# Attention and ternary FFN block on one core: the second weight mean on TensorE, sixteen rounding pieces on GpSimd, a reordered tile, x in four parts

## The chip, the core and the metric

The kernel runs on one core of one Trainium2 chip. The core has four computing engines, each with its own queue of instructions worked off in order: TensorE (PE, matrix products and transposes), VectorE (DVE), ScalarE (ACT) and GpSimd (POOL). SyncE (SP) issues the transfers between device memory and the core's on-chip memory. The engines wait for one another by semaphores. PEld is TensorE's loading of weights, which overlaps its products. The metric is the device time of one execution in microseconds (us), as the median of several runs.

## What is computed

x has 4 x 2048 rows of 512. It is normalised by row, goes through a linear attention and, on the same normalised rows, through a feed-forward network with ternary weights; the product of the two is added to x.

```python
xn = _layernorm(x, axis=-1)
# attention: 16 heads of 32, 64 random features
qkv = jnp.einsum('bnh,oh->bno', x, w_qkv)
# _feature_map(x, rf) = exp(x @ rf.T / sqrt(64) - norm(x)), of q and of k
kv = jnp.einsum('bhnf,bhnd->bhfd', k_prime, v)
normalizer = jnp.einsum('bhnf,bhf->bhn', q_prime, k_prime.sum(axis=2))
out = jnp.einsum('bhnf,bhfd->bhnd', q_prime, kv) / (normalizer[..., None] + 1e-06)
s = jnp.einsum('bnh,oh->bno', out, w_out) + b_out
# ternary weights: gamma is a mean over the whole matrix
gamma = jnp.mean(jnp.abs(W)) + EPS
Wq = jnp.sign(W / gamma) * jnp.minimum(jnp.round(jnp.abs(W / gamma)), 1.0)
h = layernorm(gelu(jnp.einsum('btd,hd->bth', x, absmean(W_fc))), ln_w, ln_b)
g = _silu(jnp.einsum('bth,dh->btd', h, absmean(W_proj)))
x = x + s * g
```

## The kernel before

**Stages.** x is cut into 16 tiles of 512 rows, 4 to a batch; a tile has 4 subtiles of 128 rows. Each batch b ("row" in the code) passes through: the key and value tiles (`kv_tile`; for batch 0 `setup_tile(t)`, t = 0 to 3, which also prepares the weights), the query tiles (`first_q_tile`, then `q_tile(b, t)` for t = 1 to 3), and the feed-forward tiles (`ffn_tile`). While one stage runs, the next one's projections are mixed in as filling work: in the last key tile the queries of tile 0 (`query(g)` on TensorE, `q_high` on ScalarE, `query_low` on VectorE), in query tile t the queries of tile t+1 (`fill(d)`).

**Order.** Nothing is scheduled by a planner: each engine's order is the order in which its part of the program is written, and every dependence is a semaphore wait written out by hand. Most operations go through helpers, so that many rows of the profile have one line: L421 for nearly all matrix products, L889 for all of ScalarE's work.

**A projected 512-column block** goes this way: TensorE writes a bank; ScalarE copies it to f16 and squares it (`split_high`); GpSimd halves the square's precision (`square_high`, L1392); VectorE writes the low part of the copy (`split_low`, L1707), which frees the bank (`p_free`), and then the low part of the square (`square_low`, L1713). `square_sums` on TensorE adds the squares by head; VectorE takes roots of them (`sums_out`, `roots`, L1718 to L1743).

**The end of a key tile.** Per subtile s: TensorE's `k_features(s)`, VectorE's `minus_norm(s)` (L1748), ScalarE's exponentials `exps(s)`, TensorE's `kv_sums(s)`. In `setup_tile(3)` ScalarE also runs `pieces(place)`, with parts of the weight preparation, between them.

**A query tile.** Per pair of heads d: TensorE's `q_features(d)` and `minus_norms(d)`, ScalarE's `exp_q`, TensorE's `attend(d)` (numerators and denominators), ScalarE's `denominators(d)`, VectorE's `reciprocals(d)` (L1805 to L1809) and `numerators(d)` (L1814), ScalarE's `attention_high`. `attend(d)` needs `numerators(d - 2)`.

**The ternary weights.** Both feed-forward matrices are made in place. For each, ScalarE sums the absolute values by partition (`gpart`), VectorE reduces them to one column (`weight_total(q)`), and a sum over the partitions gives the mean: for the first matrix (q = 0) by a product with ones on TensorE (`weight_mean(0)`), for the second (q = 1) by `partition_all_reduce` on GpSimd at L1486, in `row(0)` after the fourth `square_high` of its loop's t = 1. `proj_threshold` on VectorE then makes the scale `S_IG` and signals `v_ig`. A part of the weights that is late (24 pieces of 128 x 512, list `LATE`; pieces 0 to 7 of the first matrix, 8 to 23 of the second) is made ternary in two steps of ScalarE, `round_piece(p)` (multiply, add a rounding constant) and `sign_piece(p)`. Pieces 0 to 7 are made in `setup_tile(3)`, pieces 8 to 23 in `q_tile` 1 and 2 of batch 0 (`weights(step)`).

**x** of the next tile comes by one transfer of 1 MB (`load_x(m)`, L317), issued when GpSimd has split the last subtile of the tile before (`ln_lo`); `x_stats` on VectorE (L1649) waits for it. There are 16 of these after the first.

## Time and profile before

| | |
|---|---|
| median of 3 runs | 2019.75 us (2018.78 to 2022.0) |
| the profiled execution's own time | 2019.62 us |
| its span, first to last instruction | 2017.8 us |
| TensorE busy | 1955.3 us, 97% |
| VectorE busy | 1511.6 us, 75% |
| ScalarE busy | 1083.4 us, 54% |
| GpSimd busy | 429.2 us, 21% |

The profile is of one execution. All times in it are us from the start of the span unless marked ns. "[0.80 <-DVE S L1707]" behind a row says that the engine was idle for 0.80 us before it and that VectorE's instruction of line 1707 ended the idle time. Releasers are inferred; "issue" stands where the profile shows none. The granted clock (PEclk) is TensorE's, as a share of 2.4 GHz: 0.50 is 1.2 GHz.

### The profile page before, as it was taken

The page shows a single profiled execution, that of the slowest core. Times are in us where ns is not written, and L with a number is a line of the kernel's source. Part 1 is how long each engine was busy: PE and PEld are TensorE (multiplying, and loading weights), DVE is VectorE, ACT ScalarE, POOL GpSimd, SP SyncE. Part 2 cuts the span into 40 slices and gives each one's busy share as a digit, 9 for nine tenths or more (in the row PEclk, how much of TensorE's full clock was granted, in tenths as well). Part 3 has the DMA queues.
Part 4 walks back from the last instruction along what each step waited for, and adds up shares of the span by engine and source line. Part 5 has one row for each costly group of instructions (what it writes and reads, how often), then busy time and mean ns, then how long its engine had stood idle before and what let it go on. Part 6 is the DMA issues. An engine that isn't in the chain of part 4 may idle for free. (4 is left out here: it accounts for less than half of the span.)

```text
span 2017.8 us, 40148 instructions
## 1 busy us (share of the span) xinstructions
PE 1955.3 (97%) x13731; PEld 915.2 (45%) x13763; DVE 1511.6 (75%) x2783; ACT 1083.4 (54%) x1836; POOL 429.2 (21%) x423
## 2 busy tenths in 40 slices
PE   6998899999999999999999999999999999999997
PEld 3554334444465434444455534444445653344443
DVE  6876665788977676588887687558888768657889
ACT  6776554555555453456555453456565544345554
POOL 3331000022344100012244300002225430001221
PEclk9999999999999999999999999999999999999999
DMA  5211000011110000001111000001101100000112
GB/s 185 85 64 63 1 24 9 11 52 42 42 65 32 1 1 11 0 27 57 42 43 48 27 1 1 12 0 63 37 32 59 47 7 1 1 11 11 35 38 73
DMA packets 34460, 68.68 MB, mean 34 GB/s; under 512 B 3222, under 2 KB 3356, under 8 KB 33820
## 3 DMA queue, kind: packets, MB, share of 16 engines
q1 hardware_dynamic: 34332, 66.98, 10.0%
q8 instruction: 79, 1.29, 0.3%
q14 instruction: 49, 0.40, 0.1%
HBM read 50.19 MB, written 16.78 MB: 33 GB/s over the span
## 5 line engine op out<-in xcount | busy, mean ns | idle before, releaser
L889 ACT ACTIVATE arena<-bank 128x512 f32<-128x512 f32 (+1 forms) x600 | 346.1, 596 | 299.3 <-PE bank L421 273.6
L421 PE MATMUL bank<-wpj,arena 128*128 (+1 forms) x2016 | 479.5, 379 | 4.5 <-ACT xat L889 2.0
L421 PE MATMUL bank<-xT,wfc 128*128 (+1 forms) x2048 | 481.8, 379 | 0.0
L421 PE MATMUL bank<-xT,wqkv 128*128 128x512 f16 (+1 forms) x1536 | 353.9, 383 | 2.2 <-DVE xT L1666 1.6
L889 ACT ACTIVATE arena<-arena,wn 128x512 f16<-128x512 f32 x256 | 184.8, 722 | 290.9 <-PE bank L421 288.0
L421 PEld LDWEIGHTS bank<-wpj,arena 128*128 128x128 f16 x2048 | 195.9, 98 | 253.5 <-ACT xat L889 18.2
L421 PEld LDWEIGHTS bank<-xT,wfc 128*128 (+1 forms) x2048 | 199.0, 98 | 241.7 <-issue 4.0
L1905 DVE SCALAR_TENSOR_TENSOR arena<-arena,wn 128x512 f16<-128x512 f32 x255 | 207.7, 814 | 132.9 <-ACT arena L889 127.9
L421 PEld LDWEIGHTS bank<-xT,wqkv 128*128 128x128 f16 x1536 | 145.2, 99 | 196.7 <-issue 27.8
L1914 DVE TENSOR_TENSOR arena<-arena 128x512 f32<-128x512 f32 x239 | 212.4, 889 | 0.0
L1400 POOL TENSOR_TENSOR xat<-xat,S (+1 forms) x60 | 88.6, 1477 | 438.7 <-DVE xat L1959 438.7
L421 PE MATMUL bank<-wqkv,xT 128*128 128x512 f16 x768 | 174.7, 379 | 4.2 <-DVE S L1707 2.4
L1917 DVE TENSOR_TENSOR arena<-arena 128x512 f32<-128x512 f32 x239 | 177.7, 743 | 0.0
L1392 POOL TENSOR_SCALAR arena<-arena 128x512 f16<-128x512 f32 x116 | 74.2, 639 | 414.5 <-ACT arena L889 286.6
L889 ACT ACTIVATE arena<-arena 128x512 f32<-128x512 f32 x256 | 157.0, 613 | 0.0
L421 PE MATMUL bank<-arena,kvb 128*64 128x512 f32 x512 | 125.7, 612 | 7.5 <-DVE arena L1814 6.9
L1409 POOL TENSOR_TENSOR frs<-fv,mhalf 128x4 f32<-128x4 f32 x16 | 17.4, 1088 | 523.5 <-DVE fv L1942 515.5
L889 ACT ACTIVATE arena<-arena,sc 128x512 f32<-128x512 f32 x128 | 85.4, 714 | 80.3 <-DVE arena L1748 80.3
L1707 DVE SCALAR_TENSOR_TENSOR arena<-bank,arena 128x512 f16<-128x512 f32 x100 | 68.9, 689 | 71.2 <-ACT arena L889 70.5
L421 PEld LDWEIGHTS bank<-wqkv,xT 128*128 128x128 f16 (+1 forms) x768 | 72.7, 98 | 90.3 <-issue 4.9
L889 ACT ACTIVATE arena<-bank,sc 128x512 f32<-128x512 f32 x128 | 81.0, 687 | 58.2 <-PE bank L421 57.9
L1748 DVE TENSOR_TENSOR arena<-bank,nk 128x512 f32<-128x512 f32 x128 | 82.3, 684 | 29.0 <-PE bank L421 26.2
(194 smaller groups left out, 2199.5 us busy)
## 6 DMA issues: line engine op xcount, KB each, us to landing
S<-in_L_attn_x SPq DMA_DIRECT2D x17, 1024.0 KB, 5.3
out<-xat SPq DMA_DIRECT2D x64, 256.0 KB, 2.1
kvb<-in_L_attn_x SPq DMA_DIRECT2D x62, 256.0 KB, 2.7
S<-in_L_ffn_W_proj SPq DMA_DIRECT2D x6, 1024.0 KB, 5.4
S<-in_L_attn_w_qkv SPq DMA_DIRECT2D x3, 1024.0 KB, 7.6
S<-in_L_ffn_W_fc SPq DMA_DIRECT2D x3, 1024.0 KB, 4.8
xat<-in_L_attn_w_out SPq DMA_DIRECT2D x1, 1024.0 KB, 11.9
xat<-in_L_ffn_W_fc SPq DMA_DIRECT2D x1, 1024.0 KB, 4.9
```

The lines of the kernel that those rows point to most:

```text
L421: return nc.tensor.matmul(o, lhsT, rhs, start=start, stop=stop, skip_group_check=True, **kw)
L889: return nc.scalar.activation(o, i, f, **kw)
L1392: g.tensor_scalar(high[:, gg, :], src[:, gg % 2, :], 1.0 / SQ_LIFT, 0.0, ALU.mult, ALU.add).then_inc(g_sqh, 1)
L1400: g.tensor_tensor(y, y, S[:, ds((e % 16) * D, D)], ALU.mult).then_inc(g_us, 1)
L1409: g.tensor_tensor(frs[:, :], fv[:, :], mhalf[:, :], ALU.pow).then_inc(g_rs, 1)
L1707: v.scalar_tensor_tensor(dst[:, 1, g, :], src[g % 2][:, :], QK_DOWN, dst[:, 0, g, :], ALU.mult, ALU.subtract).then_inc(p_free, 1)
L1748: v.tensor_tensor(kp[:, s % 2, h * D:(h + 1) * D].rearrange("p (h f) -> p h f", f=NF), kfeat[(2 * s + h) % 3][:, :].rearrange("p (h f) -> ...
L1905: v.scalar_tensor_tensor(gl[:, i, :], gbuf[:, i, :], wn[:, ds(j, 1)], gh[:, i, :], ALU.mult, ALU.subtract).then_inc(v_gl, 1)
L1914: v.tensor_tensor(accg, accg, gbuf[:, i, :], ALU.add).then_inc(v_accg, 1)
L1917: v.tensor_tensor(accs, accs, gsq[:, i, :], ALU.add).then_inc(v_accs, 1)
```

## The change

1. The sum over partitions for the second matrix is made on TensorE (`weight_mean(1)`, in `first_q_tile` before `norms_T`), in a column of bank 2; `proj_threshold` moves into VectorE's `first_q_tile`, and TensorE's next `attend`, which writes that bank, waits for `v_ig`. `partition_all_reduce` is gone.
2. `round_piece` of pieces 8 to 23 is GpSimd's, spread between its `square_high` instructions of the query tiles; ScalarE keeps the signs, one step earlier in some places.
3. In `setup_tile(3)` ScalarE runs `pieces(9)` with `pieces(10)` after the last `q_high`; VectorE runs `minus_norm(3)` ahead of `xT_out(3)` and `query_low(2)`.
4. In every `first_q_tile` TensorE runs `q_features(f, qk0, 0)` ahead of `square_sums`.
5. In the key tile that follows an FFN, `project_v(0)` and `project_v(1)` no longer wait for `p_free`.
6. `load_x` issues four transfers of 256 KB, each after its own subtile.

```diff
             def load_x(m):
                 src = snap(sp, m % (B * TB))
-                sp.wait_ge(ln_lo, 4 * m)
-                sp.dma_start(xln, x_v[ds(src, 1)].rearrange("a p s d -> p (a s) d")).then_inc(x_in, 16)
+                for s in range(SUB):
+                    sp.wait_ge(ln_lo, 4 * m + s - 3)
+                    sp.dma_start(xln[:, s, :], x_v[ds(src, 1), :, s, :].rearrange("a p d -> p (a d)")).then_inc(x_in, 16)
...
-            def project_v(u, off, s, low=None):
-                pe.wait_ge(p_free, u + 4 + s + 1)
+            def project_v(u, off, s, low=None, waits=True):
+                if waits:
+                    pe.wait_ge(p_free, u + 4 + s + 1)
...
+                q_features(f, qk0, 0)
                 square_sums(32 * b + 16, 8 * b + 4)
                 fill(0)
-                q_features(f, qk0, 0)
                 fill(1)
...
                 pe.wait_ge(a_dn, q4 + 3 + 2)
+                if b == 0:
+                    weight_mean(1)
                 norms_T(4 * b + 1, b)
...
                 minus_norms(0)
+                if b == 0:
+                    pe.wait_ge(v_ig, 2)
                 attend(q4 + 3, f, 3)
...
-                    project_v(u, off, s)
+                    project_v(u, off, s, waits=not after_ffn)
...
                 def weights(step):
                     if b == 0 and t < TB - 1:
-                        p = 8 * t + step
-                        late_ternary(8, 24, p)
-                        if p == 23:
-                            late_ternary(8, 24, 24)
+                        sign_piece(8 * t + step)
...
                 exps(2)
-                pieces(9)
+                if t < 3:
+                    pieces(9)
                 q_high(2)
                 exps(3)
                 q_high(3)
-                pieces(10)
+                if t == 3:
+                    pieces(9)
+                    pieces(10)
...
+            def round_piece(p):
+                part, dst, q = LATE[p // 4]
+                pool.wait_ge(v_ig, 2)
+                pool.wait_ge(ld_proj[(3, 4, 2, 5)[p // 4 - 2]], 16)
+                pool.wait_ge(a_gpart, 2 * NJ)
+                w = dst[:, p % 4 * D:(p % 4 + 1) * D]
+                g.tensor_scalar(w, w, col(S_IG), ROUNDING, ALU.mult, ALU.add).then_inc(g_rnd, 1)
...
                     for gg in range(KD):
+                        if b == 0 and t > 1:
+                            round_pieces(t, gg)
                         square_high(32 * b + 16 + 4 * t, 8 * b + 4 + t, gg)
-                    if b == 0 and t == 1:
-                        pool.wait_ge(v_gsum, 2)
-                        g.partition_all_reduce(gall[:, :], gsum[:, 1:2], P, SUM).then_inc(g_sum, 1)
```

**ScalarE, end of `setup_tile(3)`**, before: the row with x2 at the top is `exps(2)`, the next one `exps(3)`; `S<-bank` with the row after it is one `q_high`; `wfc<-xat` is a sign, `xat<-xat` a rounding.

```order
L889 ACTIVATE arena<-arena,sc 128x512 x2
L889 ACTIVATE wfc<-xat,sc 128x512
L889 ACTIVATE xat<-xat,sc 128x512
L889 ACTIVATE wfc<-xat,sc 128x512
L889 ACTIVATE xat<-xat,sc 128x512
L889 ACTIVATE S<-bank 128x512
L889 ACTIVATE arena<-bank 128x512
L889 ACTIVATE arena<-arena,sc 128x512 x2
L889 ACTIVATE S<-bank 128x512
L889 ACTIVATE arena<-bank 128x512
L889 ACTIVATE wfc<-xat,sc 128x512
```

The same place of the changed kernel, whose lines are numbered a few higher:

```order
L893 ACTIVATE arena<-arena,sc 128x512 x2
L893 ACTIVATE S<-bank 128x512
L893 ACTIVATE arena<-bank 128x512
L893 ACTIVATE arena<-arena,sc 128x512 x2
L893 ACTIVATE S<-bank 128x512
L893 ACTIVATE arena<-bank 128x512
L893 ACTIVATE wfc<-xat,sc 128x512
L893 ACTIVATE xat<-xat,sc 128x512
L893 ACTIVATE wfc<-xat,sc 128x512
L893 ACTIVATE xat<-xat,sc 128x512
L893 ACTIVATE wfc<-xat,sc 128x512
```

Four weight pieces have moved from between `exps(2)` and `q_high(2)` to behind the last `q_high`.

**GpSimd, query tiles of batch 0**, before: seven `square_high`, then the all-reduce with an instruction of its own on either side, then eight `square_high`.

```order
L1392 TENSOR_SCALAR arena<-arena 128x512 x7
L1486 ISA
L1486 ISA gall<-gsum 128x1
L1392 ISA
L1392 TENSOR_SCALAR arena<-arena 128x512 x8
```

The same place of the changed kernel (L1396 is `square_high`, L1488 a rounding):

```order
L1396 TENSOR_SCALAR arena<-arena 128x512 x7
L1488 TENSOR_SCALAR S<-S,sc 128x512 x4
L1396 TENSOR_SCALAR arena<-arena 128x512
L1488 TENSOR_SCALAR S<-S,sc 128x512 x2
L1396 TENSOR_SCALAR arena<-arena 128x512
L1488 TENSOR_SCALAR S<-S,sc 128x512 x2
L1396 TENSOR_SCALAR arena<-arena 128x512
L1488 TENSOR_SCALAR S<-S,sc 128x512 x2
L1396 TENSOR_SCALAR arena<-arena 128x512
```

The three special instructions are gone, and four roundings stand ahead of the eighth `square_high`, two ahead of each of the next.

**TensorE, start of `first_q_tile`**, before (`heads` is `square_sums`, `xT,wqkv` a `fill`, `S,rfb` is `q_features`):

```order
L421 MATMUL bank<-arena 33x64 x32
L421 MATMUL bank<-heads,arena 128x4 x32
L421 MATMUL bank<-xT,wqkv 128x512 x12
L421 MATMUL bank<-S,rfb 128x512 x6
L421 MATMUL bank<-xT,wqkv 128x512 x12
L551 MATMUL bank<-ident,nrm 128x128 x4
L583 MATMUL bank<-ident,kvs 64x33 x16
```

and in the changed kernel:

```order
L420 MATMUL bank<-arena 33x64 x32
L420 MATMUL bank<-S,rfb 128x512 x6
L420 MATMUL bank<-heads,arena 128x4 x32
L420 MATMUL bank<-xT,wqkv 128x512 x24
L551 MATMUL bank<-ident,nrm 128x128 x4
L583 MATMUL bank<-ident,kvs 64x33 x16
```

The six products of `q_features` now stand ahead of `square_sums`, and the two fills follow each other.

## Rows read from the trace of the kernel before

**Rows 1.** Who waited for whom, TensorE, whole span: us in total, times, longest.

```profile
PE bank L448 <- DVE mq L1544: 12.1, 1, 12.1
PE bank L421 <- DVE arena L1814: 6.9, 5, 5.7
PE bank L421 <- ACT arena L889: 5.9, 4, 3.7
```

**Rows 2.** Windows: bounds, length, TensorE busy (instructions), granted clock, DMA share, GB/s.

```profile
152.74:300.72 147.98, 132.03 (x892) 0.95 0.09 29
666.00:793.44 127.44, 125.43 (x893) 1.00 0.01 1
```

**Rows 3.** Timeline of TensorE, end of setup_tile(3): start, us, instruction, idle before.

```profile
167.35 1.09 PE L421 MATMUL bank<-arena 128*33 128x64 f32 x32 [3.70 <-ACT arena L889]
169.85 1.01 PE L421 MATMUL bank<-heads,arena 128*128 128x4 f16 x32 [1.41 <-DVE arena L1713]
170.72 5.08 PE L421 MATMUL bank<-xT,wqkv 128*128 128x512 f16 x12
```

**Rows 4.** Timeline of ScalarE in the same stretch: exps(2), q_high(2), exps(3).

```profile
158.13 1.33 ACT L889 ACTIVATE arena<-arena,sc 128x512 f32<-128x512 f32 x2 [2.16 <-DVE arena L1748]
...
162.15 0.58 ACT L889 ACTIVATE S<-bank 128x512 f16<-128x512 f32 x1
...
165.97 1.33 ACT L889 ACTIVATE arena<-arena,sc 128x512 f32<-128x512 f32 x2 [2.76 <-DVE arena L1748]
```

**Rows 5.** Timeline of GpSimd: the all-reduce and the two square_high behind it.

```profile
196.32 0.40 POOL L1486 PARTITION_ALL_REDUCE gall<-gsum  x1 [5.70 <-issue]
210.24 1.82 POOL L1392 TENSOR_SCALAR arena<-arena 128x512 f16<-128x512 f32 x2 [13.51 <-issue]
```

**Rows 6.** Timeline of VectorE: square_low behind them.

```profile
210.88 0.69 DVE L1713 SCALAR_TENSOR_TENSOR arena<-arena 128x512 f16<-128x512 f16 x1 [7.08 <-POOL arena L1392]
```

**Rows 7.** Timeline of TensorE: norms_T; attend(1) and fill(2) of q_tile 1, batches 0 and 1.

```profile
196.87 0.38 PE L551 MATMUL bank<-ident,nrm 128*128 128x128 f16 x4 [0.85 <-issue]
...
214.58 3.68 PE L421 MATMUL bank<-arena,kvb 128*64 128x512 f32 x8 [5.73 <-DVE arena L1814]
218.20 3.56 PE L421 MATMUL bank<-xT,wqkv 128*128 128x512 f16 x12
...
714.23 1.94 PE L421 MATMUL bank<-arena,kvb 128*64 128x512 f32 x8
716.10 2.76 PE L421 MATMUL bank<-xT,wqkv 128*128 128x512 f16 x12
```

**Rows 8.** TensorE's waits from 222 to 300 us.

```profile
PE bank L421 <- ACT arena L889: 2.2, 3, 0.8
PE bank L421 <- DVE S L1798: 0.7, 2, 0.4
```

**Rows 9.** TensorE's waits from 500 to 2000 us, batches 1 to 3.

```profile
PE bank L421 <- DVE arena L1713: 3.2, 3, 1.1
PE bank L421 <- DVE S L1707: 2.4, 3, 0.8
```

**Rows 10.** Timeline of VectorE, first_q_tile of batch 1: add_kv and norms_out.

```profile
683.33 1.40 DVE L1763 TENSOR_TENSOR kvs<-bank,kvs 33x512 f32<-33x512 f32 x2
685.16 0.42 DVE L1779 COPY nrmT<-bank 128x512 f16<-128x512 f16 x1 [0.43 <-PE bank L551]
```

**Rows 11.** Instructions by line: count, ns least/median/most, first to last start.

```profile
L1392 POOL TENSOR_SCALAR arena<-arena x116: 610/621/1392, 28.9 to 1734.1; 128x512 f16<-128x512 f32 x116
L1400 POOL TENSOR_TENSOR xat<-xat,S x60: 1267/1277/2616, 394.7 to 1994.5; - x54, 128x512 f32<-128x512 f32 x6
L1713 DVE SCALAR_TENSOR_TENSOR arena<-arena x116: 675/693/1094, 31.1 to 1734.7; 128x512 f16<-128x512 f16 x116
L1809 DVE STREAM_TRANSPOSE arena<-arena x64: 711/712/714, 187.7 to 1769.1; 128x512 f32<-128x512 f32 x64
```

**Rows 12.** Timeline of VectorE: `x_stats` of setup_tile(3).

```profile
122.97 2.47 DVE L1649 BATCH_NORM_STATS2 bst<-S 128x6 f32<-128x512 f32 x4 [1.81 <-DMA S<-in_L_attn_x]
```

More of the change, by code:

```diff
@@ L35 @@
 AX = mybir.AxisListType
-SUM = bass.bass_isa.ReduceOp.add
 P = 128
@@ L237, in build_program @@
         a_whi, v_wlo, v_tern = sem("a_whi"), sem("v_wlo"), sem("v_tern")
-        a_rnd, a_tern, g_sum, v_ig = sem("a_rnd"), sem("a_tern"), sem("g_sum"), sem("v_ig")
+        a_rnd, a_tern, g_rnd, v_ig = sem("a_rnd"), sem("a_tern"), sem("g_rnd"), sem("v_ig")
         ld_proj = [sem(f"ld_proj{k}") for k in range(6)]
@@ L916, in round_piece @@
                 part, dst, q = LATE[p // 4]
-                act.wait_ge(v_ig, q + 1)
-                if q and p % 4 == 0:
-                    act.wait_ge(ld_proj[(3, 4, 2, 5)[p // 4 - 2]], 16)
-                if q == 0:
-                    act.wait_ge(ld[part], 32)
+                act.wait_ge(v_ig, 1)
+                act.wait_ge(ld[part], 32)
                 w = dst[:, p % 4 * D:(p % 4 + 1) * D]
@@ L927, in sign_piece @@
                 part, src, q = LATE[p // 4]
-                act.wait_ge(a_rnd, p + 1)
+                if q:
+                    act.wait_ge(g_rnd, p - 7)
+                else:
+                    act.wait_ge(a_rnd, p + 1)
                 act.wait_ge(a_gpart, NJ * (q + 1))
@@ L1069, in weights @@
                     if b == 0 and t < TB - 1:
-                        p = 8 * t + step
-                        late_ternary(8, 24, p)
-                        if p == 23:
-                            late_ternary(8, 24, 24)
+                        sign_piece(8 * t + step)
                 exp_q(q4, f, 0)
                 exp_q(q4, f, 1)
+                weights(0)
                 if t == 1:
@@ L1086, in q_tile @@
                     denominators(q4 + d - 1, d - 1)
+                    weights(2 * d - 1)
                     high(d)
-                    weights(2 * d - 2)
                     if t == 1 and d == 1:
@@ L1091, in q_tile @@
                     attention_high(q4 + d - 1, t, d - 1)
-                    weights(2 * d - 1)
+                    weights(2 * d)
                 denominators(q4 + 3, 3)
-                weights(6)
                 if t < TB - 1:
@@ L1476, in kv_tile, with round_pieces @@
                 query_squares(3)
+            def round_piece(p):
[5 more added lines that the diff above has]
+                g.tensor_scalar(w, w, col(S_IG), ROUNDING, ALU.mult, ALU.add).then_inc(g_rnd, 1)
+            def round_pieces(t, gg):
+                if t == 2 and gg == 0:
+                    for p in range(8, 12):
+                        round_piece(p)
+                if t == 2 and gg:
+                    round_piece(10 + 2 * gg)
+                    round_piece(11 + 2 * gg)
+                if t == 3 and gg == 0:
+                    round_piece(18)
+                    round_piece(19)
+                if t == 3 and gg == 3:
+                    round_piece(20)
+                    round_piece(21)
             def row(b, last):
@@ L1482, in row @@
                     for gg in range(KD):
+                        if b == 0 and t > 1:
+                            round_pieces(t, gg)
                         square_high(32 * b + 16 + 4 * t, 8 * b + 4 + t, gg)
[L1484 to L1486 removed]
+                if b == 0:
+                    round_piece(22)
+                    round_piece(23)
                 with pool.Fori(1, TB) as t:
@@ L1615, in proj_threshold @@
             def proj_threshold():
-                dve.wait_ge(g_sum, 1)
-                thresholds(1, gall[:, :])
+                dve.wait_ge(pe_gsum, 2)
+                thresholds(1, small[:, 81:82])
             def make_ternary(i, *pieces):
@@ L1646, in x_stats @@
             def x_stats(m):
-                dve.wait_ge(x_in, 16 * m + 16)
+                dve.wait_ge(x_in, 64 * m + 16)
                 for s in range(SUB):
@@ L1844, in first_q_tile @@
                 norm_rows(4 * b + 1, 8 * b + 5)
+                if b == 0:
+                    proj_threshold()
                 norms_out(4 * b + 1)
@@ L1869, in q_tile @@
                 fill(0)
-                if b == 0 and t == 1:
-                    proj_threshold()
                 if t == 1:
@@ L2279, in later_tail @@
                 xT_out(t + 1, soff, 2)
-                query_low(2)
-                xT_out(t + 1, soff, 3)
+                if t < 3:
+                    xT_out(t + 1, soff, 3)
                 minus_norm(3)
+                if t == 3:
+                    xT_out(t + 1, soff, 3)
                 if t == 1:
                     low_rows(4, 3, S_O, 2, 3)
+                query_low(2)
                 query_low(3)
```

1 line of the change is left out of this document (removed).

## The prediction, made before the changed kernel ran

> **What bounds the kernel now.** The page gives TensorE 1955.3 of 2017.8 us, so a change pays only where TensorE idles or runs at half clock: 62.5 us of idle in all. I read TensorE's waits first [rows 1]. The longest, 12.1 us, is the start (x and the first weights come in) and no edit touches it. The next two hold single waits of 5.7 and 3.7 us, both in batch 0. The windows say how much there is [rows 2]: from the third `k_features` of the last key tile to the feed-forward stage, batch 0 takes 147.98 us and batch 1 takes 127.44 us for the same work (892 and 893 products). So 20.5 us are lost in batch 0, part of it to the clock, whose mean there is 0.95 against 1.00. That is the ceiling for the edits of batch 0, but for what the new order of `q_features` adds.
>
> **Part 1, the end of `setup_tile(3)`.** TensorE idles 3.70 us for `exps(3)` and 1.41 us for `square_low(3)`; the clock then falls, and the following `fill(0)` takes 5.08 us [rows 3] where the same 12 products take 2.76 us at full clock [rows 7]. That is 3.70 + 1.41 + 2.32 = 7.4 us. The cause is ScalarE's order: `exps(2)` ends at 159.5, but `q_high(2)` starts only at 162.15, behind four weight pieces (2.7 us, 0.69 us each); VectorE had `split_low(2)`, which needs it, ahead of `minus_norm(3)`, and `exps(3)` came at 165.97 [rows 4]. After the change `q_high(2)` runs at 159.4 and `minus_norm(3)` waits for no split: `exps(3)` at about 160.4, over before TensorE has done `kv_sums(2)` at 163.6. The next limit is `q_high(3)`, ready at 162.6, whose chain over GpSimd and VectorE (two instructions of ScalarE, then 0.62 and 0.69 us [rows 11]) ends near 165.3, and `q_features(0)`, now ahead of `square_sums`, fills TensorE up to there. The seven pieces left (4.8 us by 0.69 each) now stand behind `q_high(3)`, to 168.5, and the first two absolute sums after them to about 169.8, so `fill(0)`, done at 168.9, is split 0.9 us late; `split_low(0)` and `add_kv` (0.68 and 1.40 us [rows 10]) then hold the transposes of kvs some 1.0 us. Gain 7.4 - 1.0 = 6.4 us; bounds 4.5 (the pieces delay more) and 7.4.
>
> **Part 2, the all-reduce.** Busy 0.40 us, but GpSimd is idle 5.70 us before it and 13.51 us behind it, with no releaser [rows 5]; the page's row for GpSimd and the program order show a special instruction on either side of it, so I read both gaps as its set-up and the return from it. Behind it stands the eighth `square_high`; VectorE waits 7.08 us for that [rows 6], its reciprocals and numerators stand behind, and TensorE idles 5.73 us. The clock falls again: `attend(1)` takes 3.68 and `fill(2)` 3.56 us instead of 1.94 and 2.76 [rows 7]. Sum 5.73 + 1.74 + 0.80 = 8.3 us. What is late next: without the stall `square_high` follows `high(0)`, and I walk ScalarE and VectorE forward from there: `numerators(3)` of tile 0 end about 1.2 us before TensorE wants them for `attend(1)`. So the stall goes, with perhaps 0.2 us of waiting for exponentials; 8.1 us. Bounds 5 and 8.5.
>
> What comes for it: one product with a 128 x 1 column on TensorE, 0.35 us as batch 0's first one was, in the gap of 0.85 us ahead of `norms_T`, in which TensorE waits for the norms anyway [rows 7]: nothing; 0.35 us if that gap were gone. VectorE's two tiny instructions (0.3 us) stand ahead of `norms_out`, where it waits 0.5 us for the transposes: nothing, and 0.3 us without that cover. The wait for `v_ig` ahead of `attend(3)` is over 3 us early.
>
> **Part 3, the roundings on GpSimd.** ScalarE loses 16 instructions of 0.7 to 0.8 us in two query tiles. TensorE idles there 2.2 us for ScalarE and 0.7 us for the rows behind it [rows 8], with rests 3.2 us in all, and in batch 1 nothing: without roundings between `attention_high` and `denominators(3)` these waits should go, less about 0.3 us in tile 1, where VectorE is still catching up. Gain 2.9 us; bounds 1.5 and 3.2. GpSimd pays 16 instructions that the trace doesn't show with these operands (f32 to f32, scale read from memory). Nearest are the one-input rows, median 0.62, most 1.39 us, and the two-input rows, 1.28, most 2.62 us [rows 11]. I take 0.9 us, nearest to the one-input form. The first four start when `v_ig` comes, some 6.7 us before `square_high` of `fill(0)` is due, so up to 1.6 us each is hidden; each later pair has a period of 5.5 us. The load of the last quarter waits for piece 15's sign, some 20 us before its first rounding: covered.
>
> The price for neighbours: beside GpSimd some of VectorE's two-input instructions lengthen, `square_low` from 0.69 to 1.09 us at most, while the transposes of `reciprocals` never do (711 to 714 ns in 64) [rows 11]. 16 x 0.4 = 6.4 us is the upper bound if every piece met one, all of it on the path; zero is the lower. I take 0.2, since VectorE idles a third of these tiles.
>
> The Trainium skill, "GPSIMD Engine Reference", section "Key points", has GpSimd sharing its SBUF interfaces with VectorE, with contention for VectorE's instructions of two SBUF inputs, which speaks against this edit. The trace agrees for `square_low`. By the rule alone the change would give back up to those 6.4 us; it is rival C.
>
> **Part 4, batches 1 to 3.** `project_v(1)` waits 0.8 us in each for `split_low(3)` [rows 9]. The bank it writes was emptied 9 us earlier, so without the wait it starts at once, and `square_sums`, next to need VectorE, has 1.3 us left. 3 x 0.8 = 2.4 us; bounds 0 and 2.4. `square_sums` waits 1.05 us in each for `square_low` [rows 9]; `q_features` (0.66 to 0.76 us) now runs inside that. But `square_sums` itself comes no earlier, and VectorE's norms and `add_kv` hang on it; `norms_out` waits only 0.43 us for TensorE behind them [rows 10]. So 0.4 us is kept of each 0.75: 1.2 us; bounds 0.6 and 2.2.
>
> **Part 5, x in four.** VectorE's one long wait for x outside the start is 1.81 us [rows 12]. It goes, but the third `split_low` of that tile waits for ScalarE in any case; the other tiles show 0.3 us. Nothing gained; bounds 0 and 0.6. It adds 48 issues of 0.38 us on SP, whose next work is 15 us away in the setup tiles and results to store elsewhere; nobody waits for these.
>
> **Sum**, against the profiled execution's own 2019.62 us (1.8 us of it outside the span), which is within 0.2 us of the median 2019.75: 6.4 + 8.1 + 2.9 - 0.2 + 2.4 + 1.2 = 20.8, and I add nothing for x. 2019.6 - 20.8 = 1998.8. The lower bounds of the gains, with 3 us of contention, give 4.5 + 5 + 1.5 + 0 + 0.6 - 3 = 8.6, but they don't all come together; the upper ones 24.7.
>
> **Rivals.** A, as above: 1996 to 2001.5. B, the stall moves: when the wait for GpSimd is gone, the chain `denominators`, `reciprocals`, `numerators`, `attention_high`, longer by one sign on either side, becomes late in tile 1, and 3 to 5 us of Part 2 stay as short waits. For it: 1.2 us of room is thin. Against: batch 1 runs the same chain with no wait. 2002.8. C, contention: VectorE pays 3 to 6 us beside the roundings. Against: VectorE is a third idle there. 2003. D, the delayed pieces cost more than I say in Part 1: high(0) and high(1) late, TensorE idle 2 to 3 us and, if that is long enough, at half clock once more, as after the 3.70 us [rows 3]; Part 1 gives 2. 2003.2. E, slower: the rounding with its scale from memory is slow on GpSimd. Sixteen pieces and eight `square_high` have from about 191 us (the new `v_ig`) to 260 us (the new place of the last sign), 69 - 5 = 64 us, 4.0 us each; from 4.0 us on every further us costs 16, so above 4.0 + 20.8 / 16 = 5.3 us a piece the kernel is slower than before; at 6 us it ends near 2031. Against: four times the nearest median. F, the all-reduce wasn't what filled the 13.51 us and `square_high` is as late as before: 8.1 us less, 2007. Against: in batch 1 the same place has no wait.
>
> **How the numbers follow.** A 0.73, B 0.08, C 0.07, D 0.06, F 0.03, E 0.02, and 0.01 that the parts cancel. Predicted is A, 1998.8. From 1995.5 to 2005.0 lie A to D. A measurement of this kernel can tell about 0.2% (4 us) from no change. Faster 0.97, same 0.01, slower 0.02.
>
> **What would show it.** Right: no all-reduce; GpSimd's `square_high` at most 1 us behind `high(0)`; no TensorE wait over 1.2 us after the start; clock 1.00 from 150 to 300 us; that stretch, 147.98 us before, at about 130.5; project_v(1) with no wait. Wrong: a wait of TensorE for VectorE's numerators in `q_tile` 1 (B), `square_low` near 1.1 us in many rows (C), idle time ahead of the kvs transposes over 2 us (D), roundings over 2 us (E).

## The result, and the profile of the changed kernel

| | kernel before | changed kernel |
|---|---|---|
| median of the runs | 2020.37 us (2018.78 to 2022.0, 4 runs) | 2000.39 us (2000.11 to 2001.45, 4 runs) |
| the profiled execution's own time | 2019.62 us | 2000.58 us |
| its span | 2017.8 us | 1998.8 us |
| TensorE idle in the span (span less its busy time) | 62.5 us | 48.4 us |
| GpSimd busy | 429.2 us | 444.9 us |

The ratio is 0.9904, with a 95% interval of 0.9892 to 0.9916. Predicted was 1998.8 us from 2019.6, a gain of 20.8 us; the profiled executions differ by 19.0 us. The forecast case (A) came, 1.8 us short.

**Where TensorE still waits**, the view of who waited for whom over the whole span, changed kernel (us in total, times, longest). It answers to [rows 1].

```profile
PE bank L447 <- DVE mq L1572: 11.7, 1, 11.7
PE bank L583 <- DVE kvs L1791: 3.2, 4, 1.4
PE bank L420 <- DVE arena L1735: 3.2, 5, 1.0
...
PE bank L420 <- DVE arena L1842: 1.5, 4, 0.8
```

The start is as it was. The single waits of 5.7 us (numerators, now L1842) and 3.7 us (`exps(3)`, ScalarE) are gone. What remains is longer than 1 us in one place only, ahead of the transposes of kvs (L583): 1.4 us in batch 0. That wait was forecast at 1.0, and "no TensorE wait over 1.2 us after the start" is the one sign of being right that did not come. L1735 is `split_low`, and 1.9 of its 3.2 us, in batches 1 to 3, are the one surprise of this result.

**The stretch that held the loss**, the windows view: bounds, length, TensorE, its weight loads, VectorE, ScalarE, GpSimd (busy, instructions), granted clock, DMA share, GB/s. It answers to [rows 2].

```profile
152.53:283.79 131.26, 126.55 (x895) 51.65 (x891) 97.11 (x204) 78.53 (x149) 24.96 (x32) 1.00 0.10 33
```

131.26 us in place of 147.98, at a clock of 1.00 in place of 0.95: 16.7 us. Forecast was "about 130.5". So all but 2.3 us of the gain lies in batch 0, where the forecast put 17.2 us; batches 1 to 3 brought about 2.1 us where it put 3.6.

**The end of setup_tile(3)**, timeline of ScalarE (start, us, instruction, idle before): `exps(2)`, the first row of `q_high(2)`, `exps(3)`, the first row of `q_high(3)`. It answers to [rows 4].

```profile
157.92 1.33 ACT L893 ACTIVATE arena<-arena,sc 128x512 f32<-128x512 f32 x2 [2.17 <-DVE arena L1776]
159.16 0.58 ACT L893 ACTIVATE S<-bank 128x512 f16<-128x512 f32 x1
...
160.11 1.33 ACT L893 ACTIVATE arena<-arena,sc 128x512 f32<-128x512 f32 x2
162.46 0.60 ACT L893 ACTIVATE S<-bank 128x512 f16<-128x512 f32 x1 [1.02 <-PE bank L420]
```

and of TensorE behind it, to the transposes of kvs (answers to [rows 3]):

```profile
162.35 1.98 PE L420 MATMUL bank<-arena 128*33 128x64 f32 x64
164.27 0.82 PE L420 MATMUL bank<-S,rfb 64*128 64x512 f16 x6
...
165.94 5.34 PE L420 MATMUL bank<-xT,wqkv 128*128 128x512 f16 x24
171.12 0.39 PE L551 MATMUL bank<-ident,nrm 128*128 128x128 f16 x4
172.91 0.58 PE L583 MATMUL bank<-ident,kvs 33*64 33x33 f32 x16 [1.40 <-DVE kvs L1791]
```

`exps(3)` starts at 160.11 (forecast 160.4, before 165.97), and the last two `kv_sums` run as one row of 64 products with no wait between them. The two fills take 5.34 us together; the first alone took 5.08 at half clock.

**GpSimd behind the mean**, timeline, answers to [rows 5]:

```profile
190.41 2.71 POOL L1488 TENSOR_SCALAR S<-S,sc 128x512 f32<-128x512 f32 x4 [6.51 <-DVE sc L1634]
197.05 0.62 POOL L1396 TENSOR_SCALAR arena<-arena 128x512 f16<-128x512 f32 x1 [3.92 <-issue]
197.76 1.87 POOL L1488 TENSOR_SCALAR S<-S,sc 128x512 f32<-128x512 f32 x2
```

The rows with a special instruction and their idle 5.70 and 13.51 us are gone. Four roundings take 2.71 us, 0.68 us each; all sixteen have a median of 0.70 and a maximum of 1.71 us, where I had taken 0.9. No special instruction stands ahead of `square_high` (L1396) any more.

**TensorE in q_tile 1**, timeline, answers to [rows 7]:

```profile
190.10 0.40 PE L551 MATMUL bank<-ident,nrm 128*128 128x128 f16 x4 [0.49 <-DVE nrm L1801]
...
194.17 1.94 PE L420 MATMUL bank<-arena,kvb 128*64 128x512 f32 x8 [0.76 <-DVE arena L1842]
...
202.54 1.94 PE L420 MATMUL bank<-arena,kvb 128*64 128x512 f32 x8
204.41 2.76 PE L420 MATMUL bank<-xT,wqkv 128*128 128x512 f16 x12
```

`attend(1)` (202.54) and `fill(2)` (204.41) have no wait and take 1.94 and 2.76 us: full clock (2.4 GHz) from end to end. The price stands one line higher: `attend(3)` of tile 0 now waits 0.76 us for `numerators(1)`; before it was 0.25:

```profile
200.41 1.94 PE L421 MATMUL bank<-arena,kvb 128*64 128x512 f32 x8 [0.25 <-DVE arena L1814]
```

**Batch 1, the tile behind the FFN.** TensorE, VectorE and SyncE in the same 12 us (SyncE's x4 is the four parts of x):

```profile
560.93 5.35 PE L420 MATMUL bank<-xT,wqkv 128*128 x24 [0.39 <-DVE arena L1735]
```

```profile
557.13 2.47 DVE L1677 BATCH_NORM_STATS2 bst<-S 128x6 f32<-128x512 f32 x4 [1.58 <-DMA S<-in_L_attn_x]
559.52 0.41 DVE L1681 BATCH_NORM_AGGREGATE mv<-bst 128x2 f32<-128x6 f32 x4
559.97 0.17 DVE L1683 TENSOR_SCALAR ve<-mv 128x4 f32<-128x4 f32 x1
560.18 0.69 DVE L1735 SCALAR_TENSOR_TENSOR arena<-bank,arena 128x512 f16<-128x512 f32 x1
```

```profile
549.78 0.35 SPq L342 DMA_DIRECT2D out<-xat  x1
550.24 0.37 SPq L338 DMA_DIRECT2D kvb<-in_L_attn_x  x1
550.66 2.24 SPq L316 DMA_DIRECT2D S<-in_L_attn_x  x4
```

`project_v(1)` lost its 0.80 us of waiting, as forecast. But 23 us later the third block of the next key tile's projection (`project_T`, the row x24 is its third and fourth block) waits 0.39 us (1.0 and 0.5 in the next two batches), where [rows 9] had no such wait. The chain backwards: the third block, the `split_low` that frees its bank, three small instructions, `x_stats`, x. And x is late because SyncE issued its four parts in one go, from 550.66 to 552.90, behind a store and a row load.

### The profile page after: what moved, and what is told of

It reads as the page before. It is cut to its first block and busy times, and to the rows that moved or that the text cites. A ratio compares the mean times of both kernels' runs of the same rounds, so it can differ in the third digit from the quotient of the medians.

```text
span 1998.8 us, 40236 instructions
## 1 busy us (share of the span) xinstructions
PE 1950.4 (98%) x13765; PEld 914.4 (46%) x13765; DVE 1512.6 (76%) x2783; ACT 1071.7 (54%) x1820; POOL 444.9 (22%) x438
## 5 line engine op out<-in xcount | busy, mean ns | idle before, releaser
L420 PE MATMUL bank<-wpj,arena 128*128 (+1 forms) x2048 | 484.9, 379 | 2.8 <-ACT xat L893 1.7
L420 PE MATMUL bank<-xT,wqkv 128*128 128x512 f16 (+1 forms) x1536 | 349.9, 381 | 3.9 <-DVE arena L1735 1.9
L1396 POOL TENSOR_SCALAR arena<-arena 128x512 f16<-128x512 f32 x116 | 75.2, 648 | 384.1 <-ACT arena L893 261.2
L1735 DVE SCALAR_TENSOR_TENSOR arena<-bank,arena 128x512 f16<-128x512 f32 x100 | 68.9, 689 | 70.5 <-ACT arena L893 69.7
```

What stands on the lines that cost most here:

```text
L420: return nc.tensor.matmul(o, lhsT, rhs, start=start, stop=stop, skip_group_check=True, **kw)
L1396: g.tensor_scalar(high[:, gg, :], src[:, gg % 2, :], 1.0 / SQ_LIFT, 0.0, ALU.mult, ALU.add).then_inc(g_sqh, 1)
L1735: v.scalar_tensor_tensor(dst[:, 1, g, :], src[g % 2][:, :], QK_DOWN, dst[:, 0, g, :], ALU.mult, ALU.subtract).then_inc(p_free, 1)
```

## The experiments

One number helps to compare profiled executions. What happens in the first 158 us differs by up to 1.2 us from one profiled execution to the next (the start of TensorE's `k_features(3)` in `setup_tile(3)`, the row with 0.37 us of idle time behind `minus_norm`, lies between 157.97 and 158.46 us in twelve kernels and at 159.16 in tile3_only). All edits to the queries lie behind it. "Rest" below is the span less that start. It is split at the first row of batch 0's feed-forward stage (`xT,wfc`): "batch 0" is the part ahead of it, "behind" the part after it, nearly all of it batches 1 to 3. Medians are over 4 or 5 runs, beside runs of the kernel before with a median of 2019.9 to 2020.5.

| kernel | median | span | rest | batch 0 | behind |
|---|---|---|---|---|---|
| before | 2020.37 | 2017.8 | 1859.56 | 142.48 | 1717.08 |
| changed | 2000.39 | 1998.8 | 1840.77 | 125.76 | 1715.01 |
| mean_only | 2013.05 | 2010.4 | 1852.04 | 134.64 | 1717.40 |
| tile3_only | 2012.75 | 2012.1 | 1852.94 | 136.29 | 1716.65 |
| round_act | 2003.21 | 2001.4 | 1843.03 | 128.78 | 1714.25 |
| q_behind | 2001.31 | 1998.0 | 1839.90 | 125.71 | 1714.19 |
| v_waits | 2001.59 | 1999.2 | 1841.23 | 125.75 | 1715.48 |
| x_one | 2000.92 | 1998.9 | 1840.74 | 125.72 | 1715.02 |
| x_ahead | 1998.47 | 1996.7 | 1838.40 | 125.76 | 1712.64 |
| x_ahead_v_waits | 2001.24 | 1999.5 | 1841.24 | 125.74 | 1715.50 |
| kv_norms_first | 1998.59 | 1996.9 | 1838.44 | 124.78 | 1713.66 |
| thr_behind | 1999.47 (1 run) | 1997.7 | 1839.61 | 125.71 | 1713.90 |
| best | 1996.91 | 1995.4 | 1836.94 | 124.78 | 1712.16 |

How finely can these columns be read? Where batch 0's program is the same (changed, v_waits, x_one, x_ahead, x_ahead_v_waits) its stretch agrees to 0.04 us. Behind it the same program differs more: 1716.65 to 1717.40 in before, mean_only and tile3_only, 1713.90 to 1715.01 in changed, round_act and thr_behind. So one profile shows an effect of a few tenths in batch 0 and none under about 1 us behind it, and a difference of "rest" holds both.

### Batches 1 to 3: what became of the 2.4 us

Two edits crossed: project_v's waits restored or not, x early or not; and one kernel with x in a single transfer. The expectations call TensorE's new wait one "for the fill of query tile 0"; that name is wrong, it is the third block of the next key tile, as above. The rows and numbers they speak of are these.

```diff
-                    project_v(u, off, s, waits=not after_ffn)
+                    project_v(u, off, s)
```

> The changed kernel with one edit undone: project_v(0) and project_v(1) behind an FFN wait for p_free again. The prediction's Part 4 gave their removal 3 x 0.8 = 2.4 us; by that this run ends at 2000.4 + 2.4 = 2002.8 us. Theory after reading the new trace: the 0.80 us in each batch did not go, most of it stands 6 us later, as a wait of TensorE for the fill of query tile 0 (0.39, 1.0 and 0.5 us in the three batches), because split_low is behind x_stats on VectorE and x_stats waits for x. By it this run ends at 2000.4 + 2.4 - 1.9 = 2000.9 us, TensorE waits 0.8 us at project_v(1) in each batch, the three waits at the fill are gone, and VectorE's wait for x in that tile falls from 1.58 to about 0.8 us.

Measured: rest 1841.23, 0.46 us more than the changed kernel; by the median 1.2 us more, with ranges that overlap (2001.01 to 2002.41 against 2000.11 to 2001.45). The median, 2001.59, lies between the 2000.9 of my theory and the 2002.8 of the prediction. TensorE's wait is back at its old place and the ones at the third block are gone:

```profile
537.84 2.75 PE L420 MATMUL bank<-wqkv,xT 128*128 128x512 f16 x12 [0.80 <-DVE S L1735]
```

So removing these waits was worth 0.5 to 1.2 us in the changed kernel, not 2.4. Against round_act and thr_behind, which have the changed kernel's program there but waited 0.9 and 0.8 us less for `split_low`, it is 1.2 and 1.6 us in "behind": the figure is uncertain by as much as x's landings vary.

```diff
                     row_in(n3, 0)
                     row_in(n3, 1)
+                    load_x(snap(sp, n0 + TB + 2), 0, 1, 2)
                     row_out(n3, 0)
                     row_in(n3, 2)
-                    load_x(snap(sp, n0 + TB + 2))
+                    load_x(snap(sp, n0 + TB + 2), 3)
```

> The changed kernel with one more edit: in the tile behind an FFN SyncE issues parts 0, 1 and 2 of x ahead of the store of row 0 and the load of row 2, and part 3 where all four stood. Theory: the queue of SyncE is what makes x late. Part 3, alone, is issued at 551.6 us (GpSimd's last split) and lands some 2.8 us later, before 555; VectorE's wait of 1.58 us for x goes, x_stats and the split_low behind it come 1.6 us earlier, and TensorE's three waits (0.39, 1.0, 0.5) go: 2000.4 - 1.9 = 1998.5 us. Rival: VectorE is simply late with its own work, or x is bound by the transfer itself (1 MB at some 370 GB/s); then the waits stay within 0.3 us of what they are and the time is 2000.1 to 2000.6 us.

Measured: median 1998.47 (1998.27 to 1999.07), 1.9 us below the changed kernel, as expected; rest 2.37 less. SyncE and VectorE in the tile of above:

```profile
536.90 10.78 SPq L316 DMA_DIRECT2D S<-in_L_attn_x  x3
550.03 0.35 SPq L342 DMA_DIRECT2D out<-xat  x1
550.50 0.36 SPq L338 DMA_DIRECT2D kvb<-in_L_attn_x  x1
551.87 0.33 SPq L316 DMA_DIRECT2D S<-in_L_attn_x  x1
```

```profile
555.74 2.46 DVE L1678 BATCH_NORM_STATS2 bst<-S 128x6 f32<-128x512 f32 x4
```

Three parts go out as they come free, from 536.90 on; only the last is left behind the row load. `x_stats` has no wait for x in any of the three batches, and none of TensorE's waits for `split_low` is left there.

> Both edits: parts of x ahead on SyncE, and project_v waits again. Theory: while project_v(1) waits 0.8 us for VectorE, an earlier x is worth nothing, as in the kernel before, where TensorE had no wait behind it; so this run ends where v_waits does, 2000.9 us, and x_ahead against it shows the 2.4 us that the prediction forecast for the edit. Rival (the two are independent of one another): it ends 1.9 us below v_waits, near 1999.0 us.

Measured: 2001.24, rest 1841.24, against v_waits with 1841.23. As long as project_v waits, early x is worth nothing. With x early, taking the waits away is worth 2001.24 - 1998.47 = 2.8 us (2.9 in "behind", and the four runs of each lie apart): the whole of the forecast 2.4 and 0.4 more that nothing here explains. The first theory holds, the rival of independent edits falls.

> The changed kernel with x of the next tile again in one transfer of 1 MB. Theory: in the tile behind an FFN the four parts gain nothing, since SyncE stands behind a store and a row load until 550.7 us and issues the four together, up to 552.9; the last lands 5.5 us after GpSimd's last split, where the one transfer of the kernel before landed 5.2 us after it. So x_stats comes 0.2 to 0.3 us earlier in each of three batches, TensorE's waits there fall by as much: 1999.7 us, 0.7 us faster than the changed kernel. Rival: the parts do help, since three of four are under way earlier; then x_stats waits 2 us or more here, and the run ends near 2001.5 us. The set-up tiles of batch 0 show in either case what the parts are worth where SyncE is free: VectorE waits for x 1.8 us in one of them as before (the prediction gave that no worth, since TensorE doesn't depend on it).

The edit is `load_x` as it was before, one transfer of 1 MB. Measured: 2000.92, rest 1840.74, the changed kernel's to 0.03 us. My 0.7 us did not come: this transfer took 6.9 us from issue to landing, where the kernel before had 5.1 to 6.3 us, and its tile is worse than that of the four parts:

```profile
551.68 0.38 SPq L315 DMA_DIRECT2D S<-in_L_attn_x  x1
```

```profile
558.58 2.47 DVE L1676 BATCH_NORM_STATS2 bst<-S 128x6 f32<-128x512 f32 x4 [2.94 <-DMA S<-in_L_attn_x]
```

The other two batches came out better in return (TensorE waited 1.9 us for `split_low` in all, as in the changed kernel). At this place of SyncE's queue the parts gain and lose nothing that these runs can show. In `setup_tile(3)` they do what was said: VectorE waits 1.92 us for x in x_one and not at all in the changed kernel. TensorE's `k_features(3)` starts at 158.16 and 158.03 us, no further apart than other executions of one program there, so that wait was worth nothing that can be seen.

The Trainium skill, "DMA: Bandwidth & Descriptors", section "Anatomy of one DMA — SWDGE (gpsimd) path", says that a DMA's wait for a semaphore happens on the issuing sequencer and not in the DMA engine. The section describes transfers issued by GpSimd; those of x are SyncE's, and for them the runs agree: whatever SyncE waits for ahead of a transfer delays it, however early its own data is free, and moving three parts past two other waits brought the 1.9 us.

### Batch 0: one part at a time

**mean_only** is the kernel before with Part 2 alone (the lines of `weight_mean(1)`, `proj_threshold` and the wait for `v_ig` in the change's diff).

> The kernel before with one part of the change alone: the second matrix's mean by TensorE in place of the all-reduce, the roundings still on ScalarE. Theory (Part 2): GpSimd's idle 5.70 and 13.51 us go, with them TensorE's 5.73 us and the half clock of attend(1) and fill(2): 8.1 us, 2020.0 - 8.1 = 2011.9. Rival B (the stall moves to the chain of numerators): 3 to 5 us of it stay as short waits, 2015 to 2017. Rival F (the all-reduce didn't fill the 13.51 us): 2020. In the trace: square_high at most 1 us behind ScalarE's square, attend(1) 1.94 us, fill(2) 2.76 us.

Measured: median 2013.05, ratio 0.9964 (0.995 to 0.9977), 7.4 us below before beside it; rest 7.52 us less, batch 0's stretch 7.84 us less, 8.1 forecast. (0.48 us of the 7.84 lie ahead of `minus_norms(0)`, where the edit changes nothing.) The all-reduce was the cause; F and B fall. What is missing stands in two rows of TensorE, `attend(3)` of tile 0 (0.25 before) and `attend(3)` of tile 1 (no wait before):

```profile
200.37 1.94 PE L421 MATMUL bank<-arena,kvb 128*64 128x512 f32 x8 [0.60 <-DVE arena L1815]
...
219.57 1.94 PE L421 MATMUL bank<-arena,kvb 128*64 128x512 f32 x8 [0.65 <-ACT arena L893]
```

The second is a wait for ScalarE, whose roundings, with the stall gone, meet one more product.

**tile3_only** is the kernel before with Part 1 alone.

> The kernel before with the reordered setup_tile(3) alone (ScalarE's pieces behind q_high(3), VectorE's minus_norm(3) ahead). Theory (Part 1): TensorE's 3.70 us for exps(3) and the half clock behind it go, 1.0 to 1.4 us come back ahead of the transposes of kvs. Of the 7.4 us the 1.41 us of square_sums and the rest hang on q_features(0), which isn't moved here: it stands behind fill(0), so square_sums waits for square_low(3) some 1.6 us behind kv_sums. Forecast 6.4 less 0.7 (the length of q_features that doesn't fill that gap): 5.7 us, 2020.0 - 5.7 = 2014.3. Rival D (the delayed pieces cost more, TensorE idle 2 to 3 us more at half clock): gain 2, 2018.

Measured: 2012.75, ratio 0.9963 (0.9949 to 0.9976), 7.7 us below before by the medians; rest 6.62 us less (the profiled execution was the slowest of the five), batch 0's stretch 6.19, of which 6.49 were there at `minus_norms(0)`. So the prediction's 6.4 was right and my later correction by 0.7 was not. Without `q_features` ahead, `square_sums` waits 0.8 us for `square_low(3)`, but the transposes of kvs then wait only 0.55 us in place of 1.40: VectorE's chain is the later one there, and TensorE's order ahead of it changes nothing.

**round_act** is the changed kernel with the roundings back on ScalarE.

```diff
                     denominators(q4 + d - 1, d - 1)
-                    weights(2 * d - 1)
                     high(d)
+                    weights(2 * d - 2)
                     attention_high(q4 + d - 1, t, d - 1)
-                    weights(2 * d)
+                    weights(2 * d - 1)
...
-                        if b == 0 and t > 1:
-                            round_pieces(t, gg)
```

> The changed kernel with the sixteen roundings back on ScalarE, where the kernel before had them. Theory (Part 3): TensorE's waits of 2.2 and 0.7 us from tiles 1 and 2 come back, and the 0.5 us by which attend(3) waits longer in the changed kernel (0.76 in place of 0.25 us) goes: 2000.4 + 2.9 - 0.5 = 2002.8. Rival C, contention costs several us more than TensorE's waits show: the run ends level with the changed kernel or below, 2000. VectorE's numerators(1) then follow their transpose with no gap of 0.46 us.

Measured: 2003.21, ratio to before 0.9917 (0.9903 to 0.993), 2.8 us above the changed kernel (2002.8 expected); rest 2.26 more, batch 0's stretch, where the whole edit lies, 3.02 more (behind it x happened to land earlier, and TensorE waited 0.9 us less for `split_low`). TensorE's waits from 150 to 310 us:

```profile
PE bank L420 <- ACT arena L893: 2.9, 4, 0.8
PE bank L583 <- DVE kvs L1789: 1.4, 1, 1.4
PE bank L420 <- DVE arena L1840: 0.8, 1, 0.8
PE bank L420 <- DVE S L1824: 0.7, 2, 0.4
```

In the changed kernel the first is 0.4 us in 2; the last is 0.7 in 2 in both. So the move is worth 3.0 us, and 2.5 of them are seen as TensorE's waits for ScalarE. And the third row refutes what I had written down as the contention's price: GpSimd does nothing near 193 us here (its rows stand at 183.63 and 196.78), and `attend(3)` waits the same 0.8 us.

```profile
192.25 0.71 DVE L1835 STREAM_TRANSPOSE arena<-arena 128x512 f32<-128x512 f32 x1
193.42 0.69 DVE L1840 TENSOR_TENSOR arena<-bank,arena 128x512 f32<-128x512 f32 x1 [0.46 <-DVE arena L1835]
```

What contention there is can be summed from the groups of VectorE's instructions from 190 to 300 us. `square_low` has a mean of 734 ns beside GpSimd's roundings and 686 without; the second half of the `attention_low` group has 735 and 686; the other groups are equal to 3 ns. That is 16 x 0.05 = 0.8 us of VectorE's time. The means hide that it is two single instructions, one of each group:

```profile
204.53 1.02 DVE L1741 SCALAR_TENSOR_TENSOR arena<-arena 128x512 f16<-128x512 f16 x1
210.73 1.09 DVE L1846 TENSOR_TENSOR xat<-arena,xat 128x512 f16<-128x512 f32 x1
216.18 0.68 DVE L1846 TENSOR_TENSOR xat<-arena,xat 128x512 f16<-128x512 f32 x1
```

The third, 0.68 us, keeps its time although it lies wholly within a pair of roundings. There GpSimd's row is the longer one:

```profile
214.96 2.38 POOL L1488 TENSOR_SCALAR S<-S,sc 128x512 f32<-128x512 f32 x2
```

The six pairs take 1.36 us once, 1.87 twice and 2.37 to 2.39 three times. So GpSimd's roundings are longer by 4.1 us in all against 0.7 us for VectorE, and here that costs nothing, since GpSimd is idle behind them. That VectorE's instructions are what lengthens them is argued from the overlap, not shown by a run.

**thr_behind** asks what the 0.46 us are: `proj_threshold` stands behind `numerators(1)`.

> The changed kernel with proj_threshold behind numerators(1) in VectorE's first_q_tile, not ahead of norms_out. It asks what holds numerators(1), idle 0.46 us where the kernel before had none, and with it attend(3), which waits 0.76 us in place of 0.25. The run with the roundings on ScalarE had the same 0.46 us, so contention with GpSimd is out. Theory a: the two instructions of proj_threshold with their waits, ahead of it on VectorE, shift something in VectorE's own queue; then numerators(1) follows its transpose at once here and attend(3) waits about 0.3 us. Theory b: TensorE's product of the mean, or its fill, holds the bank; then the 0.46 us stay. Time 2000.0 to 2000.9 in both.

Measured in one run: 1999.47 us; batch 0's stretch 125.71, the changed kernel's 125.76. VectorE at the same place:

```profile
191.96 0.71 DVE L1837 STREAM_TRANSPOSE arena<-arena 128x512 f32<-128x512 f32 x1
192.77 0.69 DVE L1842 TENSOR_TENSOR arena<-bank,arena 128x512 f32<-128x512 f32 x1
193.38 0.15 DVE L1631 TENSOR_SCALAR thr<-bank 128x1 f32<-128x1 f32 x1
```

The idle time is gone, and `attend(3)` waits 0.41 us, now for the threshold itself. So the idle time came with `proj_threshold` ahead on VectorE (theory a) and not with GpSimd. TensorE is not out of it, though. In the changed kernel `numerators(1)` starts 0.05 us behind the start of TensorE's row that follows its fill:

```profile
193.02 0.39 PE L420 MATMUL bank<-nrmT,nsel 64*128 64x512 f16 x2
193.07 0.69 DVE L1842 TENSOR_TENSOR arena<-bank,arena 128x512 f32<-128x512 f32 x1 [0.46 <-DVE arena L1837]
```

The same 0.04 to 0.05 us stand there in all ten kernels that have `proj_threshold` ahead; in thr_behind, with the same program on TensorE, `numerators(1)` starts 0.31 us before that row. Why two instructions that end 2.7 us earlier leave a hole of 0.46 us four instructions on, and what the end of the fill has to do with it, the traces don't tell; it stays open. At the feed-forward stage only 0.05 us of it is left.

**q_behind** is the changed kernel with `q_features(0)` behind `fill(0)` again.

> The changed kernel with q_features(0) again behind square_sums and fill(0) in every first_q_tile. Theory (Part 4, second half, 0.4 us kept of each 0.75 us): 1.2 us more in batches 1 to 3; in batch 0 the same, and about 0.5 us more, since there square_low(3) is 0.1 us earlier against kv_sums but the rest of the chain hangs on it. 2000.4 + 1.2 + 0.5 = 2002.1 us; TensorE waits about 1.05 us ahead of square_sums and the wait for add_kv ahead of the transposes shrinks from 0.61 us to nearly none. Rival (the 0.4 us is VectorE's to decide, not TensorE's): 2000.4 to 2001.

Measured: 2001.31 (1999.85 to 2002.07) by the median, 0.9 us more, but a rest of 0.87 us less: this execution's x happened to land early (TensorE waited 0.4 us for `split_low` where the changed kernel's waited 1.9). The times don't decide it, so I read the stretch itself. In batch 1, from the last fill of the key tile to `minus_norms(0)` it takes 13.55 us (654.89 to 668.44) and 13.17 in the changed kernel (654.82 to 667.99), and the same two lengths come in batches 2 and 3: 0.38 us a batch, 1.1 in three, against 1.2 forecast. In batch 0 the same stretch is equal: my 0.5 for it was wrong.

### A version that beats both

**kv_norms_first** takes up the largest wait left, ahead of the transposes of kvs.

```diff
-                split_low(u, h4, 0)
                 add_kv(b, snap(dve, 4 * b + TB - 1))
                 norms_out(4 * b)
+                split_low(u, h4, 0)
```

> The changed kernel with one more edit: at the start of every first_q_tile VectorE runs add_kv and norms_out ahead of split_low(0), not behind it. Theory: what is left of Part 1 (TensorE idle 1.40 us ahead of the transposes of kvs in batch 0, 0.6 us in each later batch) is VectorE's order: split_low(0), 0.69 us and in batch 0 a wait of 0.69 us for ScalarE ahead of it, stands before add_kv, although nobody needs it for 2 us. Without that the transposes start at once: 1.3 us in batch 0 and 0.5 to 0.6 us in each other one, 3.0 us in all: 2000.4 - 3.0 = 1997.4. Rival: split_low(0) 1.8 us later frees its bank too late for fill(2) and the chain to kv_blocks and attend(0); then the wait appears there and the time is 2000 to 2001.

Measured: 1998.59 (1997.04 to 2000.5), 1.8 us below the changed kernel where 3.0 were forecast; rest 2.33 us less, 0.98 of it in batch 0. The waits at the transposes (3.2 us in 4) are gone, and 0.24 us comes back at `fill(2)` in each batch, as here:

```profile
173.18 2.76 PE L421 MATMUL bank<-xT,wqkv 128*128 128x512 f16 x12 [0.24 <-DVE arena L1736]
```

(This row is from **best**, the kernel with this edit and that of x_ahead.)

> The changed kernel with the two edits that each gained by themselves: three parts of x ahead on SyncE (1.9 us by the medians), and add_kv with norms_out ahead of split_low(0) (1.9 us by the spans). Theory: the waits stand in different stretches (the tile behind an FFN, the start of the query tiles), so the gains add up: 2000.4 - 1.9 - 1.9 = 1996.6 us, TensorE's wait for split_low in batches 1 to 3 is only the 0.24 us of fill(2) each. Rival: what TensorE gains in the key tiles it waits for in the query tiles, where VectorE is the later engine; then 1997.5 to 1998.5.

Measured: 1996.91 us (1996.54 to 1997.2) against a forecast of 1996.6, ratio to before 0.9885 (0.9868 to 0.9901). Rest 3.83 us less than the changed kernel's; the two edits alone gave 2.37 and 2.33. They add up but for 0.9 us, and all of that is "behind": beside x_ahead the order of VectorE brings 0.98 us in batch 0 and 0.48 behind it, where kv_norms_first alone showed 1.35. 0.7 of the difference is the luck of x's landings in that one profile (TensorE's waits for `split_low` but for those at `fill(2)` were 1.2 us there and 1.9 in the changed kernel). 3.5 us of median in all.

## Why the prediction was right, and where its sum was off

**The reading order held.** The windows of batch 0 against batch 1 gave 20.5 us to be had; 16.7 were had in that stretch, forecast 17.2 (the parts 1 to 3 and a share of the order).

| term | forecast | in the changed kernel | run that isolates it |
|---|---|---|---|
| Part 1 | 6.4 | 6.5 | tile3_only 6.6 (median 7.7) |
| Part 2 | 8.1 | 7.9 | mean_only 7.5 (median 7.4) |
| Part 3, with contention | 2.7 | 2.3 | round_act 3.0 in batch 0 (median 2.8) |
| Part 4, project_v | 2.4 | 0.5 | v_waits 0.5 (median 1.2) |
| Part 4, order of q_features | 1.2 | 1.1 | q_behind, 0.38 a batch |
| Part 5, x | 0 | 0 | x_one 0 |
| sum | 20.8 | 18.3 | measured 19.0 |

In its first three lines the third column is read from the starts of TensorE's rows, in both profiles less that of `k_features(3)`: `minus_norms(0)` 21.84 and 15.33 us, then `fill(2)`'s end, then the first row of the feed-forward stage, 142.48 and 125.76. The lines of Part 4 are TensorE's waits (2.4 and 1.9 us) and the 0.38 us a batch of q_behind. Part 3 is worth more by itself than its share here, presumably because it also pays for what Part 2 brought, the 0.65 us for ScalarE at `attend(3)` of tile 1. The 0.7 us between 18.3 and 19.0 are not assigned; they are within what x's landings vary. One sum of the prediction is wrong without effect: the upper bounds of the gains, with 0.6 for x, give 7.4 + 8.5 + 3.2 + 2.4 + 2.2 + 0.6 = 24.3 and not 24.7.

**Part 1.** Each step came: `exps(3)` 0.3 us earlier than said, the clock 1.00, pieces until 168.5, the first two absolute sums to 169.7. `split_low(0)` starts at 170.75 and `add_kv` ends at 172.8, so the transposes wait 1.40 us. I had said 1.0. Rival D, with half clock once more, did not come; kv_norms_first shows that the wait was VectorE's order.

**Part 2.** The gaps were the all-reduce's, as the neighbouring special instructions suggested. The mean on TensorE cost no visible time, but "VectorE's two tiny instructions: nothing" missed the 0.5 us that `attend(3)` waits longer. How much of these is left at the end no run shows; moving the two away brought 0.05 us to the feed-forward stage.

**Part 3.** The rounding takes 0.70 us, not 0.9, without effect. The step that failed in part is "with rests 3.2 us in all": the 0.7 us behind the rows of the output are the same with the roundings on either engine. Contention, rival C, is small: 0.7 us of VectorE's time, in two of its instructions, where the rule's bound was 6.4 and I took 0.2 on the path; none of it shows as a wait of TensorE. By the Trainium skill, "GPSIMD Engine Reference", section "Key points", instructions of VectorE with two SBUF inputs suffer; the trace agrees in part: the two longer ones have two such inputs, but so do most others beside roundings, which kept their time while the roundings were longer. The measured number decides that the edit pays.

**Part 4 is the term that was mis-sized**, by 1.2 (medians) to 1.9 (waits) of 2.4 us, and it is most of the miss. "Without the wait it starts at once, and `square_sums`, next to need VectorE, has 1.3 us left" is true and stops too early. The one that came to bind is the third block of the next key tile, through `split_low` behind `x_stats` behind x. In the kernel before TensorE came there 0.8 us later, and VectorE waited for x 0.33, 1.32 and 0.55 us in the three batches without a wait of TensorE. Part 5 had looked at x only for the longest wait of VectorE (set-up) and counted "the other tiles show 0.3 us" as nothing. That was also misread; of the kernel before:

```profile
1062.15 2.47 DVE L1649 BATCH_NORM_STATS2 bst<-S 128x6 f32<-128x512 f32 x4 [1.32 <-DMA S<-in_L_attn_x]
```

x was the next limit, with 1.3 us of waiting already on VectorE in one of the three tiles. And the split of x, which should have lifted it, stands in SyncE's queue behind a row's store, one of the two places in a batch where its parts leave together (at the other, 411.32 us in batch 0, nobody waits for x). The prediction asked which transfers the new ones delay, not what delays them.

## What to carry to other kernels

A wait that is removed must be followed to the next meeting of the two engines and then once more, through everything that is queued on the partner (here a transfer) until some row shows more slack than the gain. A transfer cut into parts is early only if the issuing queue is free when each part's data is; read what stands ahead of it in that queue. And an edit's worth depends on the others: the same edit was worth 0.5 to 1.2 us here and 2.8 us with x early, which only the crossed runs could show. A program's time should be cut at rows that both kernels have, and each piece compared for itself: in the piece with the edit a profile can be good to 0.1 us while the rest of the same execution is off by 1.

## What the runs showed of the hardware

The same 1 MB transfer of x took from 4.9 to 6.9 us from issue to landing within one execution (x_one), and TensorE's waits for the `split_low` behind it were 1.0, 1.1 and 1.9 us in round_act, thr_behind and the changed kernel, whose program is the same there. A hole of 0.46 us in VectorE's queue appeared and vanished with the place of two small instructions that end 2.7 us before it, and where it appeared it ended with TensorE's fill. Beside VectorE, sixteen GpSimd roundings took 4.1 us more than at their shortest (0.68 us each), while VectorE's instructions took 0.7 us more. And the first 158 us of the kernel vary by 1.2 us between executions, more than several of the terms above; comparing from a common row behind it made these readable.
